# Attention scores of two tokens in 32-column tiles, spread in four parts among the next chunk's features

**Profiler page.** The page is one execution under the profiler, slowest core; times in us unless marked ns, Lnnn a source line. Parts: engine busy times, 40 slices in busy tenths (PEclk is TensorE's granted clock), DMA queues, the critical chain, the costliest instruction groups (busy, mean ns, idle before and its releaser), DMA issues. The chain is left out here.

```text
span 2696.2 us, 30466 instructions
## 1 busy us (share of the span) xinstructions
PE 2568.3 (95%) x11940; PEld 2067.1 (77%) x11940; DVE 1099.4 (41%) x2162; ACT 715.7 (27%) x937; POOL 593.6 (22%) x535
## 2 busy tenths in 40 slices
PE   6999999999999999999999999699996899899998
PEld 5877777777777777888887777577775677687776
DVE  5363333344300013444455565244444573443323
ACT  2211111111111111343443343344442120222111
POOL 0000000000377701222234444222220441000101
PEclk9999999999999999999999999799997999899999
DMA  7322322222233234666777776333345641431202
GB/s 219 101 74 78 104 74 74 74 74 77 75 92 95 82 122 127 194 214 215 216 238 246 253 218 205 93 78 78 78 125 125 194 134 47 147 103 58 89 4 69
DMA packets 171993, 334.50 MB, mean 124 GB/s; under 512 B 61960, under 2 KB 98969, under 8 KB 167258
## 3 DMA queue, kind: packets, MB, share of 16 engines
q1 hardware_dynamic: 133624, 216.58, 27.3%
q0 software_dynamic: 38112, 115.90, 14.2%
q10 hardware_dynamic: 130, 0.27, 0.0%
HBM read 239.98 MB, written 92.69 MB: 123 GB/s over the span
## 5 line engine op out<-in xcount | busy, mean ns | idle before, releaser
L42 PE MATMUL p_ring<-p_whi,p_xT_hi 128*125 128x512 f32 x1760 | 703.2, 400 | 1.1 <-DVE p_wlo L392 1.1
L43 PE MATMUL p_ring<-p_wlo,p_xT_hi 128*125 128x512 f32 x1760 | 693.8, 394 | 0.0
L44 PE MATMUL p_ring<-p_whi,p_xT_lo 128*125 128x512 f32 x1760 | 693.4, 394 | 0.0
L44 PEld LDWEIGHTS p_ring<-p_whi,p_xT_lo 128*125 128x125 f32 x1760 | 326.8, 186 | 83.2
L42 PEld LDWEIGHTS p_ring<-p_whi,p_xT_hi 128*125 128x125 f32 x1760 | 326.5, 185 | 78.9 <-issue 1.5
L43 PEld LDWEIGHTS p_ring<-p_wlo,p_xT_hi 128*125 128x125 f32 x1760 | 326.6, 186 | 77.3
L436 POOL DMA_INDIRECT p_grow<-mid_y,slot_row x180 | 223.6, 1242 | 512.2 <-PE p_ps_t L759 458.5
L392 DVE TENSOR_TENSOR p_wlo<-p_raw,p_whi 128x1024 fp32r<-128x1024 f32 x104 | 126.9, 1223 | 496.6 <-ACT p_whi L388 496.6
L473 ACT ACTIVATE p_stage<-p_ring 125x512 f32<-125x512 f32 x160 | 95.7, 598 | 761.3 <-PE p_ring L44 761.3
L638 DVE SCALAR_TENSOR_TENSOR p_glo<-p_grow,slot_rc,p_ghi 128x1024 fp32r<-128x1024 f32 x180 | 230.5, 1280 | 129.2 <-ACT p_ghi L483 128.8
L483 ACT ACTIVATE p_ghi<-p_grow,slot_rc 128x1024 fp32r<-128x1024 f32 x180 | 201.2, 1146 | 267.9 <-PE p_ps_t L759 170.1
(11 more groups left out here) (189 smaller groups left out, 3397.8 us busy)
## 6 DMA issues: line engine op xcount, KB each, us to landing
p_raw<-in_w SPq DMA_DIRECT2D x26, 2048.0 KB, 9.4
mid_y<-p_stage SPq DMA_DIRECT2D x160, 240.0 KB
raw<-in_w SPq DMA_DIRECT2D x10, 2048.0 KB, 8.2
mid_tm<-p_stage SPq DMA_DIRECT2D x60, 240.0 KB
a_qk<-mid_qkT SPq DMA_DIRECT2D x20, 512.0 KB, 5.1
a_v<-mid_tm SPq DMA_DIRECT2D x160, 64.0 KB, 2.2
mid_qkT<-p_stage SPq DMA_DIRECT2D x64, 125.0 KB
mid_attnT<-a_att SPq DMA_DIRECT2D x10, 512.0 KB, 3.3
```

What stands on the lines that cost most here:

```text
L42: nc.tensor.matmul(out, a[0], b[0], start=first, stop=False)
L43: nc.tensor.matmul(out, a[0], b[1], start=False, stop=False)
L44: return nc.tensor.matmul(out, a[1], b[0], start=False, stop=last)
```

**Old kernel.**

- median of 3 runs: 2695.44 us (2691.95 to 2697.47)
- the profiled execution's own time: 2697.95 us, span 2696.2 us
- TensorE busy: 2568.3 us (95%), mean granted clock 0.979
- VectorE, ScalarE, GpSimd busy: 1099.4, 715.7, 593.6 us
- attention phase in the trace: from the first load issued at 1699.66 to the last VectorE copy, which ends at 2051.2 us

**Task.**

```python
q = (x @ Wq + bq).reshape(b, s, NH, HD)      # NH, HD, M = 16, 64, 256
k = (x @ Wk + bk).reshape(b, s, NH, HD)
v = (x @ Wv + bv).reshape(b, s, NH, HD)
qf = relu(einsum('bsnd,md->bsnm', q, rf))
kf = relu(einsum('bsnd,md->bsnm', k, rf))
scores = einsum('bsnm,bshm->bsnh', qf, kf) * HD ** -0.5
attn = softmax(scores, axis=-1)
out = einsum('bsnh,bshd->bsnd', attn, v).reshape(b, s, NH * HD)
```

**Modification.** The features are stored in groups of eight tokens. A score product now covers two tokens (32 rows by 32 columns), and four of them, for the token pairs of one group, write the four 32-partition quarters of PSUM, so a chunk's scores are [128, 16, 32] in place of 16 blocks of [128, 128]. Shift, exponential and sum are each one instruction (or one chain) per chunk. GpSimd writes the weights into a block-diagonal tile of [128, 16, 4, 32], scaled by the inverse sum times a mask of quarters; the transposes (evicted by VectorE now) and the weighing use it in the same shapes as before, and run two chunks later. TensorE's order is four equal parts for each chunk: scores of this chunk, transposes of the chunk two back, two feature units of the next, weighing of the chunk two back. A feature unit now holds both row halves, alternating, into two PSUM banks. Loops are unrolled, and the gate weights are loaded in the fourth chunk. Not shown are the declarations of semaphores, the splits of q and k, and the old bodies, which stand above.

```diff
-    CH, G, NCK = P, 16, NPAD // P
-    TG = CH // G
+    CH, NCK, TQ = P, NPAD // P, 8
+    NQ = CH // TQ
     half = KB * HC * 4
-    feat = [[mem.at(f"a_feat{s}{j}", [P, 2, NH, CH], F32, (4 * s + j) * half) for j in range(2)] for s in range(2)]
+    feat = [[mem.at(f"a_feat{s}{j}", [P, 2, NQ, NH, TQ], F32, (4 * s + j) * half) for j in range(2)] for s in range(2)]
     mem.cursor = 6 * half
     qk = [[mem.next(f"a_qk{s}{j}", [P, KB, CH], F32) for j in range(2)] for s in range(2)]
     qk_hi = [[mem.next(f"a_qk_hi{s}{j}", [P, KB, CH], F32R) for j in range(2)] for s in range(2)]
     qk_lo = [[mem.next(f"a_qk_lo{s}{j}", [P, KB, CH], F32R) for j in range(2)] for s in range(2)]
-    v2 = [mem.next(f"a_v{s}", [P, G, 2, HD], F32) for s in range(2)]
-    msk = [mem.next(f"a_msk{s}", [P, 4, P], F32) for s in range(4)]
-    mask = mem.next("a_mask", [P, P], F32)
+    v = [mem.next(f"a_v{s}", [P, NQ, 2, HD], F32) for s in range(2)]
     rfT = mem.next("a_rfT", [P, M], F32)
     rf_hi, rf_lo = mem.next("a_rf_hi", [P, M], F32R), mem.next("a_rf_lo", [P, M], F32R)
-    mx = [mem.next(f"a_mx{s}", [P, 4], F32) for s in range(2)]
-    sm = [mem.next(f"a_sm{s}", [P, 4], F32) for s in range(2)]
+    diag = [mem.next("a_diag0", [P, NQ, 4, 32], F32)]
     assert mem.cursor <= k["start"]
-    mem.cursor = k["start"] + k["bytes"]
-    prob = [mem.next(f"a_prob{s}", [P, 4, P], F32) for s in range(4)]
+    mem.cursor = k["edges_at"]
+    msk = [mem.next(f"a_msk{s}", [P, NQ, 32], F32) for s in range(2)]
+    prob = [mem.next(f"a_prob{s}", [P, NQ, 32], F32) for s in range(2)]
+    diag.append(mem.next("a_diag1", [P, NQ, 4, 32], F32))
     probT = [mem.next(f"a_probT{s}", [P, 4 * P], F32) for s in range(2)]
     att = [mem.next(f"a_att{s}", [P, KB, CH], F32) for s in range(2)]
+    same, bar = mem.next("a_same", [P, 2], F32), mem.next("a_bar", [P, 32], F32)
+    quarter = mem.next("a_quarter", [P, 4], F32)
+    mx = [mem.next(f"a_mx{s}", [P, NQ], F32) for s in range(2)]
+    sm = [mem.next(f"a_sm{s}", [P, NQ], F32) for s in range(2)]
+    inv = [mem.next(f"a_inv{s}", [P, NQ, 4], F32) for s in range(2)]
 
     with ExitStack() as ctx:
         def sem(name):
             return ctx.enter_context(nc.semaphore("a_" + name))
 
-        ps_f = ctx.enter_context(nc.psum_tensor("a_ps_f", [P, 2, HC], F32))
-        ps_s = ctx.enter_context(nc.psum_tensor("a_ps_s", [P, 2, HC], F32))
+        ps_f = ctx.enter_context(nc.psum_tensor("a_ps_f", [P, 4, HC], F32))
+        ps_s = ctx.enter_context(nc.psum_tensor("a_ps_s", [P, NQ, 32], F32))
         ps_t = ctx.enter_context(nc.psum_tensor("a_ps_t", [P, 2, HC], F32))
-        ps_o = ctx.enter_context(nc.psum_tensor("a_ps_o", [P, 2, HC], F32))
+        ps_o = ctx.enter_context(nc.psum_tensor("a_ps_o", [P, HC], F32))
...
-        v_rows = io["tm"][0:NPAD, :].rearrange("t (h d) -> h t d", d=HD)
+        v_rows = io["tm"][0:NPAD, :].rearrange("(c g u q) (h d) -> c q u h g d", u=2, q=4, g=NQ, d=HD)
...
+        UNITS = [(j, mh, kg) for j in range(2) for mh in range(2) for kg in range(2)]
+        NU = len(UNITS)
...
+            for c in range(NCK + 2):
+                if c + 2 < NCK:
+                    sp.wait_ge(qk_lo_ready, 2 * (c + 1))
+                    load_qk(c + 2)
+                if c == 3:
+                    for h in range(2):
+                        sp.dma_start(k["raw"][h][:, :, :], io["w"][STEP_GATE + h]).then_inc(k["gate_landed"][h], 16)
+                if c >= 2:
+                    d = c - 2
+                    sp.wait_ge(o_evac, 4 * (d + 1))
+                    sp.dma_start(att_rows[:, :, d * CH:(d + 1) * CH], att[d % 2][:, :, :]).then_inc(att_stored[d % 2], 16)
+                    if d + 2 < NCK:
+                        load_v(d + 2)
...
+            for c in range(NCK):
+                if c + 2 < NCK:
+                    split_low(c + 2)
+                pool.wait_ge(inv_ready, c + 1)
+                if c >= 2:
+                    pool.wait_ge(t_done, 4 * (c - 1))
+                pool.tensor_tensor(diag[c % 2][:, :, :, :], prob[c % 2][:, :, :].unsqueeze(2).to_broadcast([P, NQ, 4, 32]),
+                                   inv[c % 2][:, :, :].unsqueeze(3).to_broadcast([P, NQ, 4, 32]), ALU.mult).then_inc(p_ready, 1)
...
+            def features(c, f):
+                j, mh, kg = UNITS[f]
+                n = NU * c + f
+                for par in range(2):
+                    act.wait_ge(feat_done, 2 * n + par + 1)
+                    out = feat[c % 2][j][:, mh, :, :, :].rearrange("p b (g i r) t -> p g r i b t", g=2, r=2)[:, kg, par, :, :, :]
+                    act.activation(out, ps_f[:, 2 * (n % 2) + par, :].rearrange("p (i b t) -> p i b t", i=4, t=TQ), ACT.Relu
                                    ).then_inc(feat_evac, 1)
 
+            def exponential(c):
+                act.wait_ge(msk_ready, c + 1)
+                if c >= 2:
+                    act.wait_ge(p_ready, c - 1)
+                act.activation(prob[c % 2][:, :, :], msk[c % 2][:, :, :], ACT.Exp, scale=HD ** -0.5).then_inc(exp_done, 1)
+
+            split_high(0)
+            split_high(1)
+            for f in range(NU):
+                features(0, f)
+            for c in range(NCK + 1):
+                for f in range(NU):
+                    if c + 1 < NCK:
+                        features(c + 1, f)
+                    if f == 0 and c >= 1:
+                        exponential(c - 1)
+                    if f == 3 and c + 2 < NCK:
+                        split_high(c + 2)
...
+            def shift(c):
+                m = msk[c % 2][:, :, :]
+                dve.wait_ge(s_done, c + 1)
+                if c >= 2:
+                    dve.wait_ge(exp_done, c - 1)
+                dve.tensor_tensor(m, ps_s[:, :, :], bar[:, :].unsqueeze(1).to_broadcast([P, NQ, 32]), ALU.add).then_inc(s_read, 1)
+                dve.wait_ge(s_read, c + 1)
+                ch.link(dve.reduce_max(mx[c % 2][:, :], m, AX.X))
+                dve.tensor_tensor(m, m, mx[c % 2][:, :].unsqueeze(2).to_broadcast([P, NQ, 32]), ALU.subtract
+                                  ).then_inc(msk_ready, 1)
+
+            def total(c):
+                dve.wait_ge(exp_done, c + 1)
+                if c >= 2:
+                    dve.wait_ge(p_ready, c - 1)
+                ch.link(dve.reduce_sum(sm[c % 2][:, :], prob[c % 2][:, :, :], AX.X))
+                ch.link(dve.reciprocal(sm[c % 2][:, :], sm[c % 2][:, :]))
+                dve.tensor_tensor(inv[c % 2][:, :, :], sm[c % 2][:, :].unsqueeze(2).to_broadcast([P, NQ, 4]),
+                                  quarter[:, :].unsqueeze(1).to_broadcast([P, NQ, 4]), ALU.mult).then_inc(inv_ready, 1)
+
+            def spread(c, b):
+                n = 4 * c + b
+                dve.wait_ge(t_done, n + 1)
+                if n >= 2:
+                    dve.wait_ge(o_done, n - 1)
+                dve.tensor_copy(probT[n % 2][:, :], ps_t[:, n % 2, :]).then_inc(t_evac, 1)
+
+            def weighed(c, b):
+                n = 4 * c + b
+                if b == 0 and c >= 2:
+                    dve.wait_ge(att_stored[c % 2], 16 * (c // 2))
+                dve.wait_ge(o_done, n + 1)
+                for r in range(2):
+                    rows = slice(r * HD, (r + 1) * HD)
+                    src = ps_o[:, :].rearrange("p (n q a r u) -> p r a n u q", n=4, q=4, a=KB, r=2)
+                    o = dve.tensor_copy(att[c % 2][rows, :, 32 * b:32 * b + 32].rearrange("p a (n u q) -> p a n u q", n=4, u=2),
+                                        src[rows, r, :, :, :, :])
+                o.then_inc(o_evac, 1)
+
+            for c in range(NCK + 2):
+                if c >= 2:
+                    spread(c - 2, 0)
+                if 1 <= c <= NCK:
+                    total(c - 1)
+                for b in range(1, 4):
+                    if c >= 2:
+                        spread(c - 2, b)
+                        weighed(c - 2, b - 1)
+                if c < NCK:
+                    shift(c)
+                if c >= 2:
+                    weighed(c - 2, 3)
...
+            def features(c, f):
+                j, mh, kg = UNITS[f]
+                n = NU * c + f
+                if f % 4 == 0:
+                    pe.wait_ge(qk_lo_ready, 2 * c + j + 1)
+                if n >= 2:
+                    pe.wait_ge(feat_evac, 2 * (n - 1))
+                cols, heads = slice(mh * P, (mh + 1) * P), slice(4 * kg, 4 * kg + 4)
+                parts = ((rf_hi, qk_hi), (rf_hi, qk_lo), (rf_lo, qk_hi))
+                for i, (w, x) in enumerate(parts):
+                    for par in range(2):
+                        rows = slice(par * HD, (par + 1) * HD)
+                        o = nc.tensor.matmul(ps_f[:, 2 * (n % 2) + par, :], w[rows, cols],
+                                             x[c % 2][j][rows, heads, :].rearrange("p a t -> p (a t)"),
+                                             start=i == 0, stop=i == 2)
+                        if i == 2:
+                            o.then_inc(feat_done, 1)
+
```

(233 more changed lines are left out.)

3 lines of the change are left out of this document (removed).

**Forecast.** TensorE was taken as the bound: scores 11.5, features 6.5, transposes and weighing 5.9, switches 1.5 make 25.4 us a chunk, 7.5 less over 10 chunks (-75), plus 16 at the end: -59, 2636 us, between 2575 and 2695.

**After the run.** Faster: a run takes 2.8% less time than it did.

| | before | after |
|---|---|---|
| median | 2696.45 us | 2622.01 us (2617.46 to 2624.18) |
| ratio to before | | 0.9721, 95% interval 0.9710 to 0.9733 |
| span of the profiled execution | 2696.2 us | 2619.7 us |
| first TensorE record of the attention | 1708.02 us | 1707.38 us |
| first scores start | 1729.86 us | 1720.95 us |

What follows compares the result with a forecast made beforehand.

Steps and rivals of the forecast that it cites:

- That TensorE sets the pace: In the attention phase where the change acts, TensorE was taken as the limit: busy 232.00 of 250.00 us.
- A score record of 32 columns costs an estimated 45 ns: Scores: 256 quarter-width records a chunk at 45 ns each, 11.5 us instead of 14.12, as four can overlap.
- The stride between columns: Score products: the stride between elements falls from 64 to 16 bytes, one of two reasons given for 45 ns a record.
- The other terms: Rest of a TensorE chunk: features 6.5 us, transposes and weighing 5.9 us, switches between tile shapes 1.5 us.
- switches between tile shapes: TensorE changing between tile shapes: an estimated 1.5 us added to each chunk.
- The other engines stay below: Engines beside TensorE would stay below 25.4 us a chunk, as the softmax handles a quarter of the elements.
- Two chunks at the end with nothing beside them: End of the attention: transpose, copy, weigh and copy run alone, about 2 us of waiting in 8 steps, +16 us.
- The way it could have become slower: Score records of 32 columns costing about 0.12 us: 44 us a chunk, about 2820 us; chance of slower 0.16.
- break-even of 68: Score records: near 68 ns a record the change was to gain and lose nothing.

**Why the prediction came out right, with two wrong terms inside.**

The forecast was 59 us faster (2636 us), and the kernel became 74.4 us faster (2622 us against 2696). **The main cause is that the score products became cheap, from 14.1 to 4.7 us for each chunk of 128 tokens, worth 82 us; a new wait gives back 39 us of it.** Four kernels show it, by medians (with 128x128 scores in the new order only the amount of work is the old one, not the numbers):

| | q and k behind the v loads, as changed | q and k ahead of them |
|---|---|---|
| scores 128x128, columns 64 bytes apart, as before | 2667.9 us | 2665.4 us |
| scores 32x32 in four column tiles, columns 16 bytes apart | 2622.0 us | 2583.0 us |

So from the kernel before, 2696.7 us in the same set of runs, everything but the scores and the wait brings it to 2665.4, the scores to 2583.0, and the wait back to 2622.0.

- *That TensorE sets the pace* was right for the kernel before, and was half wrong for the changed one: there it waits for a load in five of ten chunks. With the old products put back into the new order, TensorE is busy 195.84 of 200 us; with the new ones 150.62 of 200.
- *A score record of 32 columns costs an estimated 45 ns* was the term that was mis-sized. It measured 18 ns: 64 records start within 1.17 us. Taking turns over the four column tiles is what makes it so: with the same products ordered tile by tile a record takes 53 ns and the kernel 74 us more. The term was 6.8 us a chunk too large (11.5 for 4.7). TensorEngine Tiling (Array Packing) of the Trainium skill says under Key Properties that different tiles can load weights and multiply in parallel; these two orders agree with it.
- *The stride between columns* was named for part of that estimate only, and is the larger share. With the features packed in the kernel before, and products still 128x128 and everything else in the old order, a record falls from 0.22 to 0.117 us and the kernel to 2630.2 us: 66.5 us for a new layout. In the new order with q and k first, packing the 128 columns takes the kernel from 2665.4 to 2593.7 us, and the 32-column tiles from there to 2583.0: 72 us for the stride, 10.7 for the tile shape (about 15 before a lower clock at the end took back 4). Column tiles at the old stride were not run, so the split holds for this order of the two steps.
- *The other terms* were close. Features 1.71 us a quarter, 6.8 us a chunk (6.5 forecast); transposes and weighing 0.58 and 1.06 us, 6.6 us (5.9 forecast, and 1.5 for switches between tile shapes beside it). A chunk without the wait takes 18.5 us instead of the 25.4 forecast, and the score term accounts for that difference.
- *The other engines stay below* was the step that failed. In busy time they do (VectorE 77 and ScalarE 73 of 200 us), but the SyncE queue was not looked at: it issues the next q and k behind the store of a finished chunk and 16 loads of v, which take 12 us to issue. In five chunks TensorE stands 5.9 to 7.7 us and runs on at a granted clock of 0.50 to 0.54 (1.2 GHz is 0.50), so these take 26 to 28 us instead of 18.5. With q and k moved ahead on the queue and nothing else changed the kernel took 2583.0 us: the wait costs 39 us. With the old, slow scores the same move is worth 2.5 us, which is within the noise, and in the kernel before ScalarE waits for no load of q and k between 1760 and 2010 us, so there was nothing to see.
- *Two chunks at the end with nothing beside them* was right. They take 29.0 us, of which TensorE is busy 15.0; the 16 us set down for the waits is close to the 14 us that it idles. TensorE's rows there wait 1.64 us again and again for VectorE's copy of the weighed sums out of PSUM, where the change left them one bank.
- *The way it could have become slower*, a record of 32 columns as dear as one of 128, did not occur; even tile by tile it takes 53 ns, below the break-even of 68.
- Not in the forecast: the first features, which nothing overlaps, end sooner: 13.6 us to the first scores (1707.38 to 1720.95) instead of 21.8 (1708.02 to 1729.86). That the two row halves now alternate over four PSUM banks fits this, as the old rows wait for an eviction before each of seven pairs of units, but no run parts it. And the chunks at either end are dearer than the sum has them: the first two, which have no transposes or weighing yet, take 34.2 us, where 18.5 each less 6.6 each would give 23.8 (in them TensorE stands 5.5 us while ScalarE waits for q and k); the tenth, which has no features, takes 17.2 where 11.7 would be left, with waits of 1.64 us for the same VectorE copy.

So the two errors pulled in opposite ways, and the time fell into the range partly by that luck: the gain on the scores was put about 69 us too low (10 chunks of 18.5 us instead of 25.4), and the wait not seen costs 43 us in its five chunks (39 in the medians, as the last two chunks ran slower without it). With the ends, -59 - 69 + 43 + 10 + 6 - 8 gives the 77 us by which the phase ends earlier in the trace. What stays open: the new order, the later weighing, the paired row halves and the smaller softmax together are worth 31 us (2696.7 us before, 2665.4 with the old score shape and q and k first); beyond the 8 us of the first features they cannot be told apart. And the packed 128x128 products were not run in the change's own order of loads.

**What to carry to other kernels.**

Look at how far apart the columns of a product lie before changing its shape: here the stride was worth 66 to 72 us and the small tiles 11 to 15. Small column tiles pay if neighbours in the instruction stream go to different tiles. When a change frees the engine that sets the pace, follow every queue that feeds it, the DMA issue order too: a wait that costs nothing beside a slow engine can hold up a fast one, and a load that is needed next chunk does not belong behind a store that waits for this one.

**What the runs showed of the hardware.**

- A float32 score record of 128 columns takes 0.22 us with 64 bytes between elements (weight load 310 ns, median) and 0.117 us when they lie side by side (192 ns), at the same granted clock (1.00 in both stretches). SBUF — State Buffer of the Trainium skill, in the note on cachelines under Door 1, says that each access which crosses to a new 16-byte line pays a penalty; the direction agrees. No run here parts 16 bytes, the stride inside the tiles, from 4.
- Four column tiles in turn start a record every 18 ns, one tile alone every 53 ns.
- After waits of 5.9 to 7.7 us without work TensorE went on at a granted clock of 0.50 to 0.54. In the last two chunks, where it works about half of the time, the clock differed between the traces of kernels that do the same there, and their length with it: 26.8 us at 1.00, 29.0 at 0.88, 29.7 at 0.83, 33.6 at 0.64. So a few microseconds between two of these kernels can be the clock at the end and not the edit.
- Issuing 16 loads of v (64 KB each, in rows of 256 bytes) kept the queue 11 to 13 us in the changed kernel, 0.7 to 0.8 us each, while two loads of 512 KB took 1.2 to 2.5 us.
